# An encoder's state product in four column groups and its attention product in two row groups

## The chip, the cores and the metric

One NeuronCore of a Trainium2 chip runs the whole program. The metric is device microseconds of one execution, as the median of several. The engines are TensorE (matmuls; the profile calls them PE, and its loads of the stationary operand PEld), VectorE (DVE), ScalarE (ACT), GpSimd (POOL) and SyncE (SP, which issues transfers). They run side by side and wait for each other on semaphores. TensorE writes to PSUM, eight banks of 512 float32 per partition.

## The reference

The program is a chain of twelve blocks (attention, mixture-of-experts and quantised linear blocks) on 16 sequences of 256 tokens with 128 features. The change lies in one of them, an encoder of 8 layers with linear attention, 16 heads of 8 features:

```
q = phi(h @ wq + bq);  k = phi(h @ wk + bk);  v = h @ wv + bv       # phi = elu + 1, per head of 8
kv  = einsum('bshd,bshm->bhdm', k, v)                               # the state of a head, 8 x 8
z   = 1 / (einsum('bshd,bhd->bsh', q, k.sum(axis=1)) + 1e-6)
att = einsum('bshd,bhdm,bsh->bshm', q, kv, z)
h   = ln(h + att @ wo + bo)
h   = ln(h + gelu(h @ w1 + c1) @ w2 + c2)                           # w1: 128 -> 512
```

All of it is float32. A head's state needs only the products of its own 8 key features with its own 8 value features.

## The kernel before

The program is written out by hand, engine by engine: each of `att2_tensor`, `att2_vector`, `att2_scalar`, `att2_gpsimd` and `att2_sync` issues its engine's instructions for the encoder in a fixed order, and semaphores tie them together. The work is cut into 128 units (`U2` = 8 layers x 16 sequences). Unit `u` is sequence `u % 16` of layer `u // 16`. The loops run over steps `g`; a step holds parts of up to five units, so that one unit's attention runs beside another's wide layer.

TensorE's order within step `g` is: `sum_states(g-1)`, `project_q(g)`, `turn_xn2(g-4)`, `project_kv(g)`, `attend(g-1)`, `narrow(g-3)` for the first 128 tokens, `turn_xn1(g-2)`, half of `narrow` for the other 128, `turn_att(g-1)`, the other half, `project_out(g-1)`, `widen(g-2)`. These are lines 3164 to 3253.

The attention of a unit goes like this. `project_kv` (L3171) writes keys and values of 256 tokens to bank 1, and VectorE's `add_bias` (L3364) adds the biases and lays both out in SBUF, with a column of ones after the values. `map_k` (L3393) with ScalarE's `exps_k` (L3532) makes phi of the keys; `map_q` (L3387) makes phi of the queries. `sum_states` (L3180) multiplies, for each 128 tokens, the 128 key features (stationary) with 128 value features and the ones: all heads against all heads, 128 x 129, of which `mask_state` (L3355, L3356) keeps the blocks of the heads. This makes the state of 128 rows and 144 columns (128 values and 16 sums of keys, one per head). `attend` (L3188) multiplies the queries with it, twice 128 tokens by 144 columns, in bank 2 beside the state product. `divide` (L3372, L3374, L3379) divides by the sums; `turn_att` (L3197) transposes the result, ScalarE's `copy_att` (L3550) copies it to SBUF, and `project_out` (L3206, L3207) follows. `widen` (L3226) writes the wide layer's 512 features to banks 5 and 6, ScalarE's `gelu` (L3562) reads them, and `narrow` (L3239, L3241) comes back to 128.

A float32 matmul stands in the trace as two records, each with its own load; a float32 transpose is one.

Other stages use parts of the TensorE array as well, and their lines serve for comparison: L1538, L1620 (32 stationary columns, four column groups) and L1603 (32 rows, four row groups) in one attention block, L1981 and L1988 (32 rows, two row groups at a time) in another, L2413 (32 stationary columns, 36 moving) in a third. L1626, L1553, L1579 and L829 use the full array, L244 transposes.

Of the kernel before, what the change touches and what calls it, by code (L numbers as in the profile page):

```python
# [8 lines left out]
ACT = mybir.ActivationFunctionType  # L9
AX = mybir.AxisListType  # L10

P = 128
B, S, D = 16, 256, 128
N = B * S
TPC = 4
CH = TPC * P
NC = N // CH
QT = S // P
BPC = CH // S
H, HD = 16, 8  # L20
# [22 lines left out]
def tile(t):  # L43
    return slice(t * P, (t + 1) * P)


def tiles(ap, inner=P):
    return ap.rearrange("p (t d) -> p t d", d=inner)
# [97 lines left out]
def ln_stats(k, s, i, combined=0):  # L146

    V, ln = k.nc.vector, s.ln(i)
    src = k.chunk(i)
    stats, mean_var = k.sb(f"stats{ln % 2}", [P, TPC * 6]), k.sb(f"mean_var{ln % VAR_RING}", [P, TPC * 2])  # L150
    if s.idx:
        V.wait_ge(k.sem("x_done"), s.x0 - NC + i + 1)
    else:
        if i >= FIRST_CHUNKS:
            V.wait_ge(k.sem("x_loaded"), 16)
    if combined:
        V.wait_ge(k.sem("combined"), combined)
    for t in range(TPC):
        k.v.count(V.bn_stats(stats[:, t * 6:t * 6 + 6], src[:, tile(t)]))
    V.wait_ge(k.v.sem, k.v.n)  # L160
    for t in range(TPC):
        m = V.bn_aggr(mean_var[:, t * 2:t * 2 + 2], stats[:, t * 6:t * 6 + 6])
    m.then_inc(k.sem("ln_var"), 1)
# [351 lines left out]
for _name, _width in LAYER.items():  # L515
    LAYER_AT[_name] = (sum(LAYER[n] for n in LAYER_AT), _width)
LAYER_WIDTH = sum(LAYER.values())
ST = P + H


def encoder_layouts(f, rows):
    layers = []
    for n in range(L2):
        a = {k[len("L2_attn_"):]: v[n] for k, v in f.items() if k.startswith("L2_attn_") and v.shape[0] == L2}
        col = lambda v: v.reshape(-1, P).T
        part = {"wq": a["Wq"], "wkv": np.concatenate([a["Wk"], a["Wv"]], 1), "wo": a["Wo"], "w1": a["W1"],
                "w2": a["W2"].reshape(NF, P, D).transpose(1, 0, 2).reshape(P, -1),
                "bkv": rows(np.concatenate([a["bk"], a["bv"]])), "bq": col(a["bq"]), "bq1": col(a["bq"]), "bo": col(a["bo"]),
                "g1": col(a["g1"]), "be1": col(a["be1"]), "c2": col(a["c2"]), "g2": col(a["g2"]),
                "be2": col(a["be2"]), "c1": col(a["c1"])}  # L530
        layers.append(np.concatenate([part[k] for k in LAYER], 1))
    layers.append(np.zeros_like(layers[0]))
    feature = np.arange(P)
    return {
        "dram_layers": np.ascontiguousarray(np.stack(layers), dtype=np.float32),
        "own_head": np.ascontiguousarray(feature[:, None] // HD == feature[None, :] // HD, dtype=np.float32),
        "own_head16": np.ascontiguousarray(feature[:, None] // HD == np.arange(H)[None, :], dtype=np.float32),
        "L2_final": np.concatenate([rows(f["L2_attn_gf"]), rows(f["L2_attn_bef"])], 1),
    }

# [1358 lines left out]
def rows32(r):  # L1899
    return slice(32 * r, 32 * r + 32)  # L1900
# [1232 lines left out]


U2 = L2 * B
KV = 2 * P + 1
LOW, HIGH = slice(0, S), slice(S, 2 * S)


def layer_weights(k, u):  # L3140
    wt = k.sb(f"layer{u // B % 2}", [P, LAYER_WIDTH])
    return {name: wt[:, a:a + width] for name, (a, width) in LAYER_AT.items()}
# [7 lines left out]
def att2_tensor(k, s):  # L3150

    T = k.nc.tensor
# [21 lines left out]
    def sum_states(u):  # L3174
        kk, kv = k.sb(f"e2_k{u % 2}", [P, S]), k.sb(f"e2_kv{u % 2}", [P, QT * KV])
        T.wait_ge(k.sem("e2_qk"), u + 1)
        if u:
            T.wait_ge(k.sem("e2_att"), u)
        for t in range(QT):
            m = T.matmul(k.bank[2][:, 0:P + 1], kk[:, tile(t)], kv[:, t * KV + P:(t + 1) * KV],  # L3180
                         start=(t == 0), stop=(t == QT - 1))
        m.then_inc(k.sem("e2_summed"), 1)

    def attend(u):
        q, state = k.sb(f"e2_q{u % 2}", [P, S]), k.sb("e2_state", [P, ST])
        T.wait_ge(k.sem("e2_state"), u + 1)
        for t in range(QT):
            m = T.matmul(k.bank[2][:, P + 1 + t * ST:P + 1 + (t + 1) * ST], q[:, tile(t)], state[:, :], start=True, stop=True)  # L3188
        m.then_inc(k.sem("e2_attended"), 1)

    def turn_att(u):
# [77 lines left out]
    for g in range(LEAVE + 2 * NC):  # L3269
        if 1 <= g <= U2:  # L3270
            sum_states(g - 1)
# [8 lines left out]
        if 1 <= g <= U2:  # L3280
            attend(g - 1)
# [58 lines left out]
def att2_vector(k, s):  # L3340

    V, v = k.nc.vector, k.v
# [7 lines left out]
    def mask_state(u):  # L3350
        state = k.sb("e2_state", [P, ST])
        V.wait_ge(k.sem("e2_summed"), u + 1)
        if u:
            V.wait_ge(k.sem("e2_attended"), u)
        v.count(V.tensor_tensor(state[:, 0:P], k.bank[2][:, 0:P], k.w["own_head"][:, :], ALU.mult))  # L3355
        V.tensor_scalar(state[:, P:ST], k.w["own_head16"][:, :], k.bank[2][:, P:P + 1], None,  # L3356
                        ALU.mult).then_inc(k.sem("e2_state"), 1)

    def add_bias(u):
        w, kv = layer_weights(k, u), k.sb(f"e2_kv{u % 2}", [P, QT * KV])  # L3360
        V.wait_ge(k.sem("e2_kv_made"), u + 1)
        if u % B == 0:
            V.wait_ge(k.sem("e2_prepared"), u // B + 1)
        V.tensor_tensor(kv[:, :].rearrange("p (t n) -> p t n", t=QT)[:, :, 0:2 * P],  # L3364
                        k.bank[1][:, :].rearrange("p (t n) -> p t n", t=QT),
                        w["bkv"].unsqueeze(1).broadcast_to([P, QT, 2 * P]), ALU.add).then_inc(k.sem("e2_kv"), 1)

    def divide(u):
        den, att = k.sb("e2_den", [P, QT * H]), k.sb("e2_att", [P, S])
        sums = k.bank[2][:, P + 1:P + 1 + QT * ST].rearrange("p (t n) -> p t n", t=QT)  # L3370
        V.wait_ge(k.sem("e2_attended"), u + 1)
        v.count(V.tensor_scalar(den[:, :].rearrange("p (t h) -> p t h", t=QT), sums[:, :, P:ST], 1e-6, None, ALU.add))  # L3372
        V.wait_ge(v.sem, v.n)
        v.count(V.reciprocal(den[:, :], den[:, :]))  # L3374
        V.wait_ge(v.sem, v.n)
        if u:
            V.wait_ge(k.sem("e2_att_turned"), u)
        for t in range(QT):
            m = V.tensor_tensor(att[:, tile(t)].rearrange("p (h d) -> p h d", d=HD),  # L3379
                                sums[:, t, 0:P].rearrange("p (h d) -> p h d", d=HD),  # L3380
                                den[:, t * H:(t + 1) * H].unsqueeze(2).broadcast_to([P, H, HD]), ALU.mult)
        m.then_inc(k.sem("e2_att"), 1)

    def map_q(u):
# [4 lines left out]
    def map_k(u):  # L3389
        kk, exp_k, kv = k.sb(f"e2_k{u % 2}", [P, S]), k.sb("e2_exp_k", [P, S]), k.sb(f"e2_kv{u % 2}", [P, QT * KV])  # L3390
        V.wait_ge(k.sem("e2_exp_k"), u + 1)
        V.wait_ge(k.sem("e2_kv"), u + 1)
        V.scalar_tensor_tensor(out=tiles(kk[:, :]), in0=tiles(exp_k[:, :]), scalar=1.0,  # L3393
                               in1=kv[:, :].rearrange("p (t n) -> p t n", t=QT)[:, :, 0:P],
                               op0=ALU.min, op1=ALU.max).then_inc(k.sem("e2_qk"), 1)

    def add_bo(u):
# [57 lines left out]
        name_result_rows(k, s, 1)  # L3455
        name_and_combine(k, s, 0)
    for n in range(2):
        v.count(V.memset(k.sb(f"e2_kv{n}", [P, QT * KV])[:, :].rearrange("p (t n) -> p t n", t=QT)[:, :, 2 * P:KV], 1.0))
    ln_stats(k, s, 0, s.results0 + 1 if s.after_routed else 0)
    ln_apply(k, s, 0)  # L3460
    for g in range(LEAVE + 2 * NC):
# [4 lines left out]
        if g < U2:  # L3466
            add_bias(g)
        if 1 <= g <= U2:
            divide(g - 1)
# [19 lines left out]
        if g < U2:  # L3489
            mask_state(g)  # L3490
# [16 lines left out]
def att2_scalar(k, s):  # L3507

    A, a = k.nc.scalar, k.a
# [19 lines left out]
    def exps_k(u):  # L3529
        kv = k.sb(f"e2_kv{u % 2}", [P, QT * KV])  # L3530
        A.wait_ge(k.sem("e2_kv"), u + 1)
        A.activation(tiles(k.sb("e2_exp_k", [P, S])[:, :]), kv[:, :].rearrange("p (t n) -> p t n", t=QT)[:, :, 0:P],  # L3532
                     ACT.Exp, bias=k.neg_one[:, :]).then_inc(k.sem("e2_exp_k"), 1)

    def copy_h(u):
        w = layer_weights(k, u)
# [201 lines left out]
def laid_out(a):  # L3738

    f = {k: np.ascontiguousarray(v) for k, v in a.items()}  # L3740
    rows = lambda v: np.ascontiguousarray(np.broadcast_to(v.reshape(1, -1), (P, v.size)))
    w = {
        "L0_Wg": f["L0_ffn_Wg"],
        "L0_bg": rows(f["L0_ffn_bg"]),
        "L0_WeT": np.ascontiguousarray(f["L0_ffn_We"].transpose(2, 0, 1).reshape(D, -1)),
        "L0_be": f["L0_ffn_be"],
    }
    w.update(more_layouts(f, rows))
    w.update(expert_layouts(f, rows))
    w.update(encoder_layouts(f, rows))  # L3750
    for k in BF16_CONSTANTS:
        w[k] = w[k].astype(mybir.dt.np(BF16))
    return w
# [19 lines left out]
```

## Time and profile before

| | us |
|---|---|
| median of 3 runs (lowest, highest) | 3077.5 (3072.58, 3085.89) |
| profiled execution | 3081.6 |
| its span | 3080.1 |
| TensorE busy in the span | 2560.6 (83%), 25429 matmul records |
| VectorE, ScalarE, GpSimd busy | 2111.2, 1804.6, 1187.4 |

The profile is of one execution, its times in us from the span's start, those of single instructions in ns where it says mean. A row of the table of stretches gives for each engine the busy us and the number of records, then the granted clock of TensorE as a share of 2.4 GHz. A row of the chain of waits is a piece of the work that ended last: start, length, engine and line, and the number of records (x4); "issue" is time in which nothing that is shown was waited for. A row of the timeline is a run of like instructions of one engine: start, length to the end of the last, line, what is written from what, stationary shape (128*32: 128 rows, 32 columns), moving shape, number. The ends of matmuls are modelled and overlap. A row of the waits is: engine and line that waited, whom for, us in all, times, longest. A row of the groups is: line, shapes, number, busy us, mean ns, idle time before and its releaser.

### The profile page before, as it was taken

The numbers are of one execution on the slowest core, as the hardware profiler recorded it, in microseconds if no ns is written. First come the engines' busy times: TensorE is split into PE (matmuls) and PEld (weight loads), VectorE is DVE, ScalarE is ACT, GpSimd is POOL, SyncE is SP. The second block draws the span as 40 slices with busy tenths as digits, with TensorE's granted clock in tenths as the row PEclk, the third lists the DMA queues.
The fourth block names the chain that finished last, engine by engine and source line by source line (L and its number), as shares of the span: only waits on it lengthen the run. The fifth ranks groups of instructions, "written<-read, shape, count | busy, mean of one in ns | idle before, by whom it ended". The sixth has DMA issues, their size and how long they took to land.

```text
span 3080.1 us, 67851 instructions
## 1 busy us (share of the span) xinstructions
PE 2560.6 (83%) x25429; PEld 2023.0 (66%) x25429; DVE 2111.2 (69%) x7745; ACT 1804.6 (59%) x3508; POOL 1187.4 (39%) x1634
## 2 busy tenths in 40 slices
PE   7889988769598775779489999999999967783886
PEld 4466665447376554546479999999999855562555
DVE  6667767854377834844588888888888886345877
ACT  5344446424254332446379999999999854452553
POOL 4200003557423755655652222222222336556412
PEclk9799999869799787679799999999999987896997
DMA  9900000015110143235100000000000001341000
GB/s 238 283 12 3 3 3 1 20 59 147 55 40 4 47 127 97 86 98 169 42 22 13 2 13 13 1 13 13 1 13 1 1 2 42 120 148 33 23 3 29
DMA packets 148391, 157.20 MB, mean 51 GB/s; under 512 B 15586, under 2 KB 123747, under 8 KB 148067
## 3 DMA queue, kind: packets, MB, share of 16 engines
q1 hardware_dynamic: 119618, 78.14, 9.6%
q0 software_dynamic: 28448, 74.71, 7.9%
q8 instruction: 206, 3.38, 0.5%
q14 instruction: 119, 0.97, 0.1%
HBM read 77.79 MB, written 75.01 MB: 50 GB/s over the span
## 4 chain that ended last, share of the span: by engine, by line
PE 42%; DVE 11%; ACT 3%; issue 2%; POOL 2%; DMA 1%; POOLq 0%; DVEq 0%; ACTq 0%
PE banks L3226 7%; PE banks L3241 7%; PE banks L3171 3%; PE banks L3207 2%; PE banks L3180 2%; PE banks L3188 2%; PE banks L3206 2%; PE banks L3164 2%; PE banks L2726 1%; PE banks L3002 1%; PE banks L3003 1%; PE banks L3004 1%; PE banks L3013 1%; PE banks L3015 1%; POOL results L1439 1%
## 5 line engine op out<-in xcount | busy, mean ns | idle before, releaser
L3323 POOL TENSOR_SCALAR shared_floats<-shared_floats 128x2 f32<-128x2 f32 x256 | 57.6, 225 | 657.5 <-DVE shared_floats L3314 656.7
L3241 PE MATMUL banks<-layer,shared_floats 128*128 128x128 f32 x2048 | 291.2, 275 | 0.0
L3241 PEld LDWEIGHTS banks<-layer,shared_floats 128*128 128x128 f32 x2048 | 258.8, 192 | 0.0
L3226 PE MATMUL banks<-shared_floats,layer 128*128 128x256 f32 x1024 | 246.8, 385 | 0.0
L3562 ACT ACTIVATE shared_floats<-banks,layer 128x256 f32<-128x256 f32 x512 | 210.4, 471 | 52.2 <-PE banks L3226 52.2
L3226 PEld LDWEIGHTS banks<-shared_floats,layer 128*128 128x128 f32 x1024 | 188.1, 194 | 20.9
L3325 POOL TENSOR_TENSOR shared_floats<-shared_floats,neg_half 128x2 f32<-128x2 f32 x256 | 183.8, 718 | 21.3
L1359 POOL DMA_INDIRECT results<-shared_floats,e_token_rows x160 | 155.1, 969 | 90.1 <-issue 48.2
L3335 DVE TENSOR_SCALAR shared_floats<-banks,shared_floats 128x128 f32<-128x128 f32 x512 | 185.6, 404 | 4.0 <-POOL shared_floats L3325 4.0
L244 PE MATMUL banks<-ident,xn 128*128 128x128 f32 x320 | 68.2, 351 | 143.6 <-issue 82.9
L2131 DVE TENSOR_REDUCE shared_floats<-banks 128x2 f32<-128x512 f32 (+3 forms) x256 | 110.5, 483 | 97.4 <-PE banks L1995 96.1
L3311 DVE BATCH_NORM_STATS2 shared_floats<-banks 128x6 f32<-128x128 f32 x512 | 125.8, 287 | 62.5 <-PE banks L3241 59.6
L2236 ACT ACTIVATE shared_floats<-banks 128x480 f32<-128x480 f32 (+1 forms) x192 | 83.7, 488 | 139.3 <-PE banks L2002 139.3
L3556 ACT ACT_TABLE_LOAD x126 | 161.7, 1283 | 2.2
L3527 ACT ACT_TABLE_LOAD x126 | 161.7, 1283 | 2.2
L255 ACT COPY xnT<-banks 128x512 f32<-128x512 f32 x72 | 42.8, 595 | 196.5 <-PE banks L244 196.3
L2964 POOL DMA_INDIRECT bins<-xn,f_bin_row x128 | 126.2, 986 | 73.8 <-DVE f_bin_row L2871 38.8
L1981 PE MATMUL banks<-shared_floats 32*128 32x128 f32 (+3 forms) x1024 | 127.2, 364 | 31.7 <-DVE shared_floats L2131 24.1
L244 PEld LDWEIGHTS banks<-ident,xn 128*128 128x128 f32 x320 | 46.5, 178 | 161.6 <-issue 101.8
L1185 POOL DMA_INDIRECT bins<-xn,f_bin_row x128 | 127.3, 995 | 63.4 <-issue 34.0
L1439 POOL DMA_INDIRECT results<-bins,result_rows x128 | 127.1, 993 | 42.1 <-issue 36.7
L3042 DVE SCALAR_TENSOR_TENSOR shared_floats<-banks,expert_weights,shared_floats 128x512 f32<-128x512 f32 x92 | 68.7, 747 | 108.3 <-ACT shared_floats L3074 104.9
(398 smaller groups left out, 8022.2 us busy)
## 6 DMA issues: line engine op xcount, KB each, us to landing
bins<-zero SPq DMA_DIRECT2D x1, 18176.0 KB, 69.4
bins<-layer SPq DMA_DIRECT2D x16, 650.0 KB, 12.9
shared_floats<-bins SPq DMA_DIRECT2D x32, 325.0 KB, 3.5
expert_weights<-in_dram_experts SPq DMA_DIRECT2D x32, 312.0 KB, 3.1
results<-results SPq DMA_DIRECT2D x32, 256.0 KB, 3.2
layer<-in_dram_layers SPq DMA_DIRECT2D x8, 902.0 KB, 4.5
results<-zero SPq DMA_DIRECT2D x1, 4096.0 KB, 16.1
bins<-xn,f_bin_row POOLq DMA_INDIRECT x256, 2.3
```

What stands on the lines that cost most here:

```text
L1185: G.indirect_dma_start(k.bins[s.run], bass.IndirectOffsetOnAxis(bin_row[:, at:at + 1], 0), rows[:, at % TPC, :], None).then_inc(k.sem(f"f1 ...
L1359: G.indirect_dma_start(k.results[:, :], bass.IndirectOffsetOnAxis(token_rows(k, m)[:, t:t + 1], 0), expert_buffers(k, m)[4][:, tile(t)], N ...
L1439: G.indirect_dma_start(to, None, k.bins8[:, :], bass.IndirectOffsetOnAxis(rows[:, at:at + 1], 0)).then_inc(k.sem(f"results_in{n % 2}"), 16)
L1981: T.matmul(k.bank[4 + r % 2][:, at_a:at_a + wide_a], q_heads[rows32(r), blk * P:(blk + 1) * P], kk[rows32(r), half_a * BK + begin_a:half_a ...
L2964: G.indirect_dma_start(k.bins8[:, :], bass.IndirectOffsetOnAxis(bin_row[:, at:at + 1], 0), xn[:, at % TPC, :], None).then_inc(k.sem(f"f1_s ...
L3226: m = T.matmul(k.bank[5 + half][:, part], w["w1"][:, tile(n)], h1[:, :], start=True, stop=True)
L3241: m = T.matmul(to, hidden[:, n * S + t * P:n * S + (t + 1) * P], w["w2"][:, tile(n)], start=False, stop=(n == NF - 1), skip_group_check=True)
L3325: G.tensor_tensor(rstd[:, :], rstd[:, :], k.neg_half[:, 0:QT], ALU.pow).then_inc(k.sem(f"{name}_rstd"), 1)
L3335: m = V.tensor_scalar(xn[:, tile(t)], src[:, tile(t)], mean_var[:, t * 2:t * 2 + 1], rstd[:, t:t + 1], ALU.subtract, ALU.mult)
L3527: A.activation(exp_q[:, :], k.bank[0][:, LOW], ACT.Exp, bias=w["bq"]).then_inc(k.sem("e2_exp_q"), 1)
L3556: a.count(A.activation(spare[:, :], k.neg_one[:, :], ACT.Gelu))
L3562: m = A.activation(hidden[:, n * S:(n + 1) * S], k.bank[5 + half][:, part], ACT.Gelu, bias=w["c1"][:, n:n + 1])
```

## The change

`sum_states` becomes four products per 128 tokens: 32 key features (4 heads) with the 32 value features of the same heads and a column of ones, each into 32 partitions of bank 2 and thereby a column group of 32 of the array. The keys and values are laid out in eight groups of 32 features and a column of ones per 128 tokens (`GROUP`, `KV`, `keys`, `by_four`); `add_bias`, `map_k` and `exps_k` follow this layout. The state becomes 128 rows and 72 columns (`ST`): rows 0 to 63 hold the heads 0 to 7, rows 64 to 127 the heads 8 to 15, and a new constant `own_half` masks both. `attend` becomes two products per 128 tokens, each with 64 rows of queries and state, into banks 5 and 6; it waits for the GELUs that read these banks, and `divide` reads both banks. The product for a unit waits for the state of the unit before, where it waited for its quotients.

```diff
--- before.py
+++ after.py
@@ -515,7 +515,7 @@
 for _name, _width in LAYER.items():
     LAYER_AT[_name] = (sum(LAYER[n] for n in LAYER_AT), _width)
 LAYER_WIDTH = sum(LAYER.values())
-ST = P + H
+ST = P // 2 + H // 2
 
 
 def encoder_layouts(f, rows):
@@ -535,6 +535,8 @@
         "dram_layers": np.ascontiguousarray(np.stack(layers), dtype=np.float32),
         "own_head": np.ascontiguousarray(feature[:, None] // HD == feature[None, :] // HD, dtype=np.float32),
         "own_head16": np.ascontiguousarray(feature[:, None] // HD == np.arange(H)[None, :], dtype=np.float32),
+        "own_half": np.ascontiguousarray(feature[:, None] // HD % (H // 2) == np.concatenate(
+            [np.arange(P // 2) // HD, np.arange(H // 2)])[None, :], dtype=np.float32),
         "L2_final": np.concatenate([rows(f["L2_attn_gf"]), rows(f["L2_attn_bef"])], 1),
     }
 
@@ -3133,8 +3135,18 @@
 
 
 U2 = L2 * B
-KV = 2 * P + 1
+GROUP = 32 + 1
+KV = 8 * GROUP
 LOW, HIGH = slice(0, S), slice(S, 2 * S)
+
+
+def keys(kv):
+
+    return kv[:, 0:QT * 4 * GROUP].rearrange("p (g n) -> p g n", n=GROUP)[:, :, 0:32]
+
+
+def by_four(ap):
+    return ap[:, :].rearrange("p (g n) -> p g n", n=32)
 
 
 def layer_weights(k, u):
@@ -3175,17 +3187,26 @@
         kk, kv = k.sb(f"e2_k{u % 2}", [P, S]), k.sb(f"e2_kv{u % 2}", [P, QT * KV])
         T.wait_ge(k.sem("e2_qk"), u + 1)
         if u:
-            T.wait_ge(k.sem("e2_att"), u)
+            T.wait_ge(k.sem("e2_state"), u)
         for t in range(QT):
-            m = T.matmul(k.bank[2][:, 0:P + 1], kk[:, tile(t)], kv[:, t * KV + P:(t + 1) * KV],
-                         start=(t == 0), stop=(t == QT - 1))
+            for r in range(4):
+                m = T.matmul(k.bank[2][rows32(r), 0:GROUP], kk[:, t * P + 32 * r:t * P + 32 * (r + 1)],
+                             kv[:, (4 * QT + 4 * t + r) * GROUP:(4 * QT + 4 * t + r + 1) * GROUP],
+                             start=(t == 0), stop=(t == QT - 1), skip_group_check=True)
         m.then_inc(k.sem("e2_summed"), 1)
 
     def attend(u):
         q, state = k.sb(f"e2_q{u % 2}", [P, S]), k.sb("e2_state", [P, ST])
         T.wait_ge(k.sem("e2_state"), u + 1)
+        if u:
+            T.wait_ge(k.sem("e2_att"), u)
+        if u >= 2:
+            T.wait_ge(k.sem("e2_gelu"), 2 * (u - 1))
         for t in range(QT):
-            m = T.matmul(k.bank[2][:, P + 1 + t * ST:P + 1 + (t + 1) * ST], q[:, tile(t)], state[:, :], start=True, stop=True)
+            for half in range(2):
+                rows = slice(P // 2 * half, P // 2 * (half + 1))
+                m = T.matmul(k.bank[5 + half][:, t * ST:(t + 1) * ST], q[rows, tile(t)], state[rows, :], start=True, stop=True,
+                             skip_group_check=True)
         m.then_inc(k.sem("e2_attended"), 1)
 
     def turn_att(u):
@@ -3352,8 +3373,11 @@
         V.wait_ge(k.sem("e2_summed"), u + 1)
         if u:
             V.wait_ge(k.sem("e2_attended"), u)
-        v.count(V.tensor_tensor(state[:, 0:P], k.bank[2][:, 0:P], k.w["own_head"][:, :], ALU.mult))
-        V.tensor_scalar(state[:, P:ST], k.w["own_head16"][:, :], k.bank[2][:, P:P + 1], None,
+        own, half = k.w["own_half"], P // 2
+        v.count(V.tensor_tensor(state[:, 0:half].rearrange("p (r d) -> p r d", d=32),
+                                k.bank[2][:, 0:32].unsqueeze(1).broadcast_to([P, 2, 32]),
+                                own[:, 0:half].rearrange("p (r d) -> p r d", d=32), ALU.mult))
+        V.tensor_scalar(state[:, half:ST], own[:, half:ST], k.bank[2][:, 32:GROUP], None,
                         ALU.mult).then_inc(k.sem("e2_state"), 1)
 
     def add_bias(u):
@@ -3361,24 +3385,28 @@
         V.wait_ge(k.sem("e2_kv_made"), u + 1)
         if u % B == 0:
             V.wait_ge(k.sem("e2_prepared"), u // B + 1)
-        V.tensor_tensor(kv[:, :].rearrange("p (t n) -> p t n", t=QT)[:, :, 0:2 * P],
-                        k.bank[1][:, :].rearrange("p (t n) -> p t n", t=QT),
-                        w["bkv"].unsqueeze(1).broadcast_to([P, QT, 2 * P]), ALU.add).then_inc(k.sem("e2_kv"), 1)
+        V.tensor_tensor(kv[:, :].rearrange("p (s t g n) -> p s t g n", s=2, t=QT, n=GROUP)[:, :, :, :, 0:32],
+                        k.bank[1][:, :].rearrange("p (t s g n) -> p s t g n", t=QT, s=2, n=32),
+                        w["bkv"].rearrange("p (s g n) -> p s g n", s=2, n=32).unsqueeze(2).broadcast_to([P, 2, QT, 4, 32]),
+                        ALU.add).then_inc(k.sem("e2_kv"), 1)
 
     def divide(u):
         den, att = k.sb("e2_den", [P, QT * H]), k.sb("e2_att", [P, S])
-        sums = k.bank[2][:, P + 1:P + 1 + QT * ST].rearrange("p (t n) -> p t n", t=QT)
+        sums = k.banks[:, 5 * CH:7 * CH].rearrange("p (s n) -> p s n", s=2)
         V.wait_ge(k.sem("e2_attended"), u + 1)
-        v.count(V.tensor_scalar(den[:, :].rearrange("p (t h) -> p t h", t=QT), sums[:, :, P:ST], 1e-6, None, ALU.add))
+        v.count(V.tensor_scalar(den[:, :].rearrange("p (t s h) -> p s t h", t=QT, s=2),
+                                sums[:, :, 0:QT * ST].rearrange("p s (t n) -> p s t n", t=QT)[:, :, :, P // 2:ST], 1e-6,
+                                None, ALU.add))
         V.wait_ge(v.sem, v.n)
         v.count(V.reciprocal(den[:, :], den[:, :]))
         V.wait_ge(v.sem, v.n)
         if u:
             V.wait_ge(k.sem("e2_att_turned"), u)
         for t in range(QT):
-            m = V.tensor_tensor(att[:, tile(t)].rearrange("p (h d) -> p h d", d=HD),
-                                sums[:, t, 0:P].rearrange("p (h d) -> p h d", d=HD),
-                                den[:, t * H:(t + 1) * H].unsqueeze(2).broadcast_to([P, H, HD]), ALU.mult)
+            m = V.tensor_tensor(att[:, tile(t)].rearrange("p (s h d) -> p s h d", s=2, d=HD),
+                                sums[:, :, t * ST:t * ST + P // 2].rearrange("p s (h d) -> p s h d", d=HD),
+                                den[:, t * H:(t + 1) * H].rearrange("p (s h) -> p s h", s=2).unsqueeze(3).broadcast_to(
+                                    [P, 2, H // 2, HD]), ALU.mult)
         m.then_inc(k.sem("e2_att"), 1)
 
     def map_q(u):
@@ -3390,8 +3418,7 @@
         kk, exp_k, kv = k.sb(f"e2_k{u % 2}", [P, S]), k.sb("e2_exp_k", [P, S]), k.sb(f"e2_kv{u % 2}", [P, QT * KV])
         V.wait_ge(k.sem("e2_exp_k"), u + 1)
         V.wait_ge(k.sem("e2_kv"), u + 1)
-        V.scalar_tensor_tensor(out=tiles(kk[:, :]), in0=tiles(exp_k[:, :]), scalar=1.0,
-                               in1=kv[:, :].rearrange("p (t n) -> p t n", t=QT)[:, :, 0:P],
+        V.scalar_tensor_tensor(out=by_four(kk), in0=by_four(exp_k), scalar=1.0, in1=keys(kv),
                                op0=ALU.min, op1=ALU.max).then_inc(k.sem("e2_qk"), 1)
 
     def add_bo(u):
@@ -3455,7 +3482,7 @@
         name_result_rows(k, s, 1)
         name_and_combine(k, s, 0)
     for n in range(2):
-        v.count(V.memset(k.sb(f"e2_kv{n}", [P, QT * KV])[:, :].rearrange("p (t n) -> p t n", t=QT)[:, :, 2 * P:KV], 1.0))
+        v.count(V.memset(k.sb(f"e2_kv{n}", [P, QT * KV])[:, :].rearrange("p (g n) -> p g n", n=GROUP)[:, :, 32:GROUP], 1.0))
     ln_stats(k, s, 0, s.results0 + 1 if s.after_routed else 0)
     ln_apply(k, s, 0)
     for g in range(LEAVE + 2 * NC):
@@ -3529,8 +3556,7 @@
     def exps_k(u):
         kv = k.sb(f"e2_kv{u % 2}", [P, QT * KV])
         A.wait_ge(k.sem("e2_kv"), u + 1)
-        A.activation(tiles(k.sb("e2_exp_k", [P, S])[:, :]), kv[:, :].rearrange("p (t n) -> p t n", t=QT)[:, :, 0:P],
-                     ACT.Exp, bias=k.neg_one[:, :]).then_inc(k.sem("e2_exp_k"), 1)
+        A.activation(by_four(k.sb("e2_exp_k", [P, S])), keys(kv), ACT.Exp, bias=k.neg_one[:, :]).then_inc(k.sem("e2_exp_k"), 1)
 
     def copy_h(u):
         w = layer_weights(k, u)

```

## Rows read from the trace of the kernel before

**Rows 1.** Stretches of the encoder: us, busy of PE, PEld, DVE, ACT, POOL, clock, DMA.

```profile
1506.00:1608.00 102.00, 86.24 (x539) 77.68 (x540) 86.47 (x354) 72.34 (x134) 65.05 (x90) 0.91 0.10 27
1608.00:2415.00 807.00, 803.10 (x5567) 739.21 (x5567) 657.78 (x2494) 753.10 (x1391) 201.71 (x429) 1.00 0.03 8
2415.00:2500.00 85.00, 74.40 (x514) 67.55 (x512) 75.87 (x330) 69.02 (x128) 29.61 (x57) 1.00 0.00 1
```

**Rows 2.** Chain of waits, one unit in the middle of the encoder.

```profile
2001.61 0.45 PE banks L3180 x4
...
2003.57 0.49 PE banks L3188 x4
...
2006.50 0.02 issue
2006.52 0.33 PE banks L3206
...
2007.40 1.73 PE banks L3226 x8
```

**Rows 3.** Timeline of the same unit, all engines.

```profile
2000.84 1.64 ACT L3562 ACTIVATE shared_floats<-banks,layer 128x256 f32<-128x256 f32 x4 [0.39 <-PE banks L3226]
...
2002.57 0.47 ACT L3523 ACTIVATE shared_floats<-banks,layer 128x256 f32<-128x256 f32 x1
...
2003.41 0.65 PE L3188 MATMUL banks<-shared_floats 128*128 128x144 f32 x4
...
2003.67 0.68 DVE L3364 TENSOR_TENSOR shared_floats<-banks,layer 128x512 f32<-128x512 f32 x1
...
2004.88 0.49 DVE L3379 TENSOR_TENSOR shared_floats<-banks,shared_floats 128x128 f32<-128x128 f32 x2
...
2005.59 0.56 ACT L3545 ACTIVATE shared_floats<-banks,layer 128x256 f32<-128x256 f32 x1
...
2005.67 0.38 PE L3197 MATMUL banks<-ident,shared_floats 128*128 128x128 f32 x2
...
2006.09 0.37 ACT L3550 COPY shared_floats<-banks 128x256 f32<-128x256 f32 x1
```

**Rows 4.** Groups of VectorE in 1608 to 2415.

```profile
L3379 DVE TENSOR_TENSOR shared_floats<-banks,shared_floats 128x128 f32<-128x128 f32 x214 | 52.2, 286 | 3.7
...
L3355 DVE TENSOR_TENSOR shared_floats<-banks,own_head 128x128 f32<-128x128 f32 x107 | 31.3, 292 | 44.0 <-PE banks L3180 44.0
```

**Rows 5.** Waits, 2425 to 2500.

```profile
PEld banks L3197 <- DVE shared_floats L3379: 11.1, 8, 1.5
```

**Rows 6.** Timeline of TensorE in an attention block with tiled products.

```profile
865.41 0.77 PE L1620 MATMUL banks<-shared_floats 128*32 128x128 f32 x32
866.12 0.49 PE L1626 MATMUL banks<-shared_floats 128*128 128x128 f32 x2
866.54 1.09 PE L1603 MATMUL banks<-shared_floats 32*128 32x128 f32 x32
867.56 0.71 PE L1553 MATMUL banks<-L_wqkvo,xnT 128*128 128x128 f32 x4
...
870.85 1.09 PE L1603 MATMUL banks<-shared_floats 32*128 32x128 f32 x32
871.87 0.66 PE L244 MATMUL banks<-ident,xn 128*128 128x128 f32 x4
872.37 0.96 PE L1579 MATMUL banks<-own_head,shared_floats 128*128 128x16 f32 x8
```

**Rows 7.** Timeline of TensorE around a product in column groups, cut at 2878.07.

```profile
2877.61 0.39 PE L829 MATMUL banks<-weightT,shared_floats 128*128 128x128 f32 x2
2877.92 0.34 PE L2413 MATMUL banks<-shared_floats 128*32 128x36 f32 x16
```

**Rows 8.** Timeline of loads for products in two row groups at a time.

```profile
176.25 0.30 PEld L1988 LDWEIGHTS banks<-shared_floats 32*128 32x128 f32 x4
...
176.54 0.19 PEld L1981 LDWEIGHTS banks<-shared_floats 32*128 32x128 f32 x2
```

## Prediction

> **What bounds the kernel now.** I read the table of stretches first [rows 1]. The encoder fills 1506 to 2500 us, and in its middle, 1608 to 2415, TensorE is busy 803.1 of 807 us at a granted clock of 1.00 (2.4 GHz), VectorE 657.8 and ScalarE 753.1. Before and after that stretch TensorE has 15.8 idle us of 102 and 10.6 of 85. Each unit (one sequence in one layer) runs the line of `mask_state` once, and that line stands 107 times in the middle stretch [rows 4]: 107 of the 128 units, 807 / 107 = 7.54 us each.
>
> The chain of waits [rows 2] shows what a unit's 7.5 us are made of: TensorE's own records, one after the other. A float32 matmul is two records (two matmuls of `sum_states`, L3180, are x4). A record costs its moving columns: 129 columns 0.45 / 4 = 0.11 us, 144 columns 0.49 / 4 = 0.12, 256 columns 1.73 / 8 = 0.22. One place is no work: "issue" 0.02, then a first record of L3206 that takes 0.33 where 0.11 is usual, so TensorE waits 0.24 us per unit for the copied attention.
>
> The timeline [rows 3] closes the loop. The attention transposes (L3197) run from 2005.67 to 2006.05; ScalarE's copy of them (L3550) starts at 2006.09, 0.04 later, and lasts 0.37; L3206 follows. So everything that TensorE does ahead of L3197 sets when the copy starts, and so the unit's length. ScalarE is close behind: the instruction before the copy (L3545) ends at 2006.15, so a shorter TensorE chain would soon meet ScalarE. VectorE has time: the quotients (L3379) end at 2005.37.
>
> **The change part by part.** *State product.* It takes out 4 records of 129 columns, 0.45 us, and puts in 8 matmuls, 16 records, with 32 stationary and 33 moving columns in four column groups. The nearest rows are L2413's, 128x32 stationary and 36 moving, also four groups [rows 7]: the first 16 records take 0.34 us to the modelled end of the last. That is a quarter of what they would take one by one, so the groups do run side by side.
>
> But a column-group product follows a full-array one here and is followed by one, and the trace shows what this costs. L829's two records start at 2877.61 and would be over at 2877.83 (2 x 0.11); L2413 starts at 2877.92: 0.09 us in which nothing is loaded ahead. On the way out, L1620's 32 records start at 865.41 and last 0.77 by their modelled end, 866.18; the full-array L1626 starts 0.06 earlier, at 866.12 [rows 6]. L1626's two records then take 0.42 until L1603, a row-group product, starts, where 0.22 is usual. The 0.20 more are that same 0.09 and 0.11 for a load of 128 weight columns that was not done ahead. Within one mode the load is hidden: in [rows 2] the records follow at their columns' price.
>
> So the block becomes 0.09 (in) + 0.34 - 0.06 (16 records and out) + 0.11 (project_q's load, now bare) = 0.48 against 0.45. The finest reading of the same rows gives 0.46; I take **+0.02 us**, with ends 0.00 and +0.06.
>
> *Attention product.* It takes out 4 records of 144 columns, 0.49 us, and puts in 4 matmuls, 8 records, with 64 rows, 128 stationary and 72 moving columns in two row groups. No row has 64 rows; the nearest have 32. Two row groups load side by side: a pair takes 0.19 us [rows 8], as one load does, and two pairs 0.30, so one pair follows another after 0.11. A load takes its 128 columns whatever its rows, so halving the rows saves no loading: four pairs, 4 x 0.11 = 0.44. The last pair then streams 72 columns, 72 / 144 x 0.12 = 0.06. In and out cost 0.09 each, and the transposes behind (L3239) load bare: L244's four records, right behind row groups, take 0.50 where 4 x 0.11 is usual, so 0.06. Sum 0.09 + 0.44 + 0.06 + 0.09 + 0.06 = 0.74 against 0.49: **+0.25 us**. As a check, L1603's 8 waves by this rule are 8 x 0.11 + 0.03 + 0.09 = 1.00, and L1603 to L1553 is 1.02 [rows 6]. Ends: +0.20, and +0.69 if the two halves took turns (8 loads, 0.44 more).
>
> The TensorEngine Tiling (Array Packing) page of the Trainium skill, Theoretical Speedup, promises up to 4x for a small dimension of at most 32 and up to 2x for at most 64. By it the two products would shrink by 0.34 and 0.25 us. That result is a rival below; for the groups running side by side the trace agrees (0.34 us for L2413's 16 records).
>
> *Waits of `attend`.* The new wait for the GELUs is over early: L3562 ends at 2002.48, the product starts at 2003.41, later still after the change, and `narrow`, next in the queue, waits for the same GELUs anyway. The waits on `e2_att` and `e2_state` come behind a `turn_att` that has waited for more already. Cost 0; a late GELU would hold `narrow` as now.
>
> *VectorE and ScalarE.* `add_bias` (0.68 us from 2003.67, before the quotients) writes runs of 32 instead of 256, `divide` reads two banks, `map_k` and `exps_k` read runs of 32. The nearest row for short runs is L3379: 128 elements in runs of 8 take 286 ns, and L3355's 128 in one run 292 [rows 4], so runs cost nothing there. I take 0, and keep the end that `add_bias` doubles (+0.68). `mask_state` does 64 and 8 elements instead of 128 and 16, a gain of under 0.1 us in an engine that waits 44.0 / 107 = 0.41 us ahead of that line. The attention product ends some 0.1 us later than before, still under `add_bias`. The 16 columns of ones are set once; `own_half` (37 KB) is one more load at the start. Both 0.
>
> *Units outside the middle.* In the last units TensorE waits for the quotients at L3197, 11.1 us in 8 waits [rows 5]; 0.27 us more on TensorE vanishes in 1.4. The first ones have idle TensorE time too. I take 0 for these 21 units; the other end is 21 x 0.27 = 5.7 us.
>
> **Sum.** 0.02 + 0.25 = 0.27 us x 107 = 28.9 us. The profiled execution took 3081.6 us (span 3080.1), 4.1 over the median and inside the three runs; on it the sum is 3110.5, on the median 3077.5 it is **3106.5 us**. With the ends 0.20 to 0.37 per unit and the 5.7 the forecast's own range is 3098 to 3123.
>
> **Rivals.**
> *Loads run ahead across the switch (faster).* Then the state product would take 0.14, the attention product 0.44: TensorE gains 0.36. ScalarE stops that: its first instruction of the unit (L3523, 2002.57) starts 0.09 after the GELUs' end, at best 0.1 earlier than that end as elsewhere, and the copy 0.06 before L3545's end. So 0.14 to 0.24 is left, 0.19 x 107 = 20 us: 3057. By the page's 4x and 2x the 0.59 per unit meets the same ScalarE limit, so also 3057. It decides as soon as 0.05 us per unit is gained net. Against it stand three switches in [rows 6, 7], each with the same 0.09.
> *Hidden by the wait at L3206 (no change).* The 0.24 swallows most of 0.27: 0.03 x 107 = 3 us, 3081. Against: the copy starts 0.04 us behind the transposes, so the wait moves with them.
> *The halves take turns (slower still).* 0.71 x 107 = 76: 3154. Against: the pairs in [rows 8].
> *VectorE becomes the bound.* `add_bias` doubled ends the quotients 0.68 later; 0.46 of that is free (2005.37 against L3197's new load at 2005.83). 0.22 more per unit: 0.49 x 107 = 52, 3130. Against: [rows 4].
>
> **How the numbers follow.** Forecast 0.72, faster 0.07, hidden 0.07, halves in turn 0.06, VectorE 0.05, the rest 0.03. A measurement of this kernel tells 0.5% (15 us) from no change. Slower by more than that: 0.72 + 0.06 + 0.05 and part of the rest, 0.84; within it 0.08; faster 0.08. The range 3088 to 3135 holds the forecast and VectorE's case and leaves out the other three (0.20).
>
> **What would show it.** A unit of 7.8 us in the middle; about 0.3 us from the last L3226 record to the first group record, which now starts with its own load; L3164 0.02 later in the unit, L3239 0.27 later; 2048 more matmul records (16 x 128) than 25429; the wait at L3206 still about 0.2. Wrong it is if L3164's load starts right behind the last group matmul, if the second half's loads stand 0.1 us behind the first's, or if L3197 waits for L3379 in the middle.

## The result, and the profile after

The changed kernel takes 3101.9 us (median of 10 runs, 3094.75 to 3113.38) against 3074.4 for the kernel before (10 runs, 3071.29 to 3085.89): 27.5 us more, a ratio of 1.0087 with a 95% interval of 1.0068 to 1.0105. The forecast was 28.9 us more. The profiled executions (3081.6 us before, 3099.7 now) differ by 18 us only: in them the encoder is 27.5 us longer from its first unit to its last, and the stages outside it, which the change leaves as they were, happen to be 9.6 us shorter together.

The stretches come first: the middle of the encoder again holds TensorE busy throughout, 834.54 us of 838, at a granted clock of 1.00 (us, then busy of PE, PEld, DVE, ACT and POOL, clock, DMA).

```profile
1602.00:2440.00 838.00, 834.54 (x7307) 697.99 (x7308) 654.01 (x2504) 761.00 (x1398) 203.32 (x431) 1.00 0.03 8
```

So the longer unit is not a waiting TensorE; it stands in TensorE's own records. The chain of waits shows one unit (L3193 is the state product, L3176 `project_q`, L3183 `project_kv`, L3208 the attention product, L3260 the transpose with which `narrow` begins behind it, L3227 `project_out`).

```profile
2001.75 0.26 PE banks L3193 x16
2002.02 0.63 PE banks L3176 x2
...
2002.86 0.87 PE banks L3183 x4
2003.73 0.60 PE banks L3208 x8
2004.33 0.26 PE banks L3260
...
2006.92 0.02 issue
2006.93 0.33 PE banks L3227
...
2007.82 1.73 PE banks L3247 x8
```

Read it against [rows 2] and two more pieces of the same unit before, `project_q` (L3164) and the transpose behind the attention product (L3239):

```profile
2002.05 0.43 PE banks L3164 x2
...
2004.06 0.11 PE banks L3239
```

The state product itself shrinks, 0.26 us where 0.45 stood, and the two records behind it grow: `project_q` has 0.63 where its two 256-column records had 0.43. Together +0.01. The attention product has 0.60 for 0.49, and the one transpose behind it 0.26 for 0.11. Together +0.26. The wait ahead of `project_out`, 0.02 and 0.22, is as before.

Why the neighbours grow, the timeline shows (start, length to the modelled end of the last).

```profile
2000.94 0.81 PE L3247 MATMUL banks<-shared_floats,layer 128*128 128x256 f32 x3
...
2001.68 0.22 PEld L3193 LDWEIGHTS banks<-shared_floats 128*32 128x32 f32 x16 [0.33 <-issue]
...
2001.94 0.30 PEld L3176 LDWEIGHTS banks<-shared_floats,layer 128*128 128x128 f32 x2
2001.94 0.70 PE L3176 MATMUL banks<-shared_floats,layer 128*128 128x256 f32 x2
...
2002.70 1.03 PE L3183 MATMUL banks<-layer,shared_floats 128*128 128x256 f32 x4
...
2003.66 0.52 PEld L3208 LDWEIGHTS banks<-shared_floats 64*128 64x128 f32 x8 [0.33 <-issue]
2003.66 0.67 PE L3208 MATMUL banks<-shared_floats 64*128 64x72 f32 x8
...
2004.26 0.14 PEld L3260 LDWEIGHTS banks<-ident,shared_floats 128*128 128x128 f32 x1
2004.26 0.33 PE L3260 MATMUL banks<-ident,shared_floats 128*128 128x128 f32 x1
...
2006.09 0.38 PE L3218 MATMUL banks<-ident,shared_floats 128*128 128x128 f32 x2
...
2006.51 0.37 ACT L3576 COPY shared_floats<-banks 128x256 f32<-128x256 f32 x1 [0.20 <-PE banks L3218]
```

The load queue is idle for 0.33 us ahead of the first load of the state product and again ahead of that of the attention product, waiting for nothing that is shown ("issue"). On the way out the first load of L3176 and its first matmul start at the same instant, 2001.94, and those of L3260 at 2004.26: these loads have not run ahead. The three L3247 records begin at 2000.94 at 0.216 each; without a switch the next would start at 2001.59, and the group's first load stands at 2001.68, the forecast's 0.09. The four L3183 records end their columns at 2003.57 by the same count, and the first load of the row groups stands at 2003.66, 0.09 again. The attention copy (L3576) still starts 0.04 us behind the transposes (2006.09 + 0.38 to 2006.51), and this time ScalarE is recorded as idle for it.

The length of a unit is the distance from its first attention transpose to the next unit's, averaged over units 21 to 110. It was 7.527 us and is 7.795, so +0.268. The 100 intervals from unit 16 to unit 116 take 779.5 us instead of 752.7; the 27 at the two ends take 239.6 instead of 238.9. The trace has 27477 matmul records where it had 25429, the 2048 more that were forecast.

VectorE's groups in the middle show that the new layout costs next to nothing (mean ns behind the busy time): `add_bias` in runs of 32 keeps its 691 ns (L3364 before, L3388 now), a quotient has 285 for 286, and the mask of 64 columns takes 224 for 292.

```profile
L3364 DVE TENSOR_TENSOR shared_floats<-banks,layer 128x512 f32<-128x512 f32 x107 | 74.0, 691 | 42.3 <-PE banks L3171 42.3
```

```profile
L3388 DVE TENSOR_TENSOR shared_floats<-banks,layer 128x512 f32<-128x512 f32 x107 | 73.9, 691 | 65.4 <-PE banks L3183 64.7
...
L3406 DVE TENSOR_TENSOR shared_floats<-banks,shared_floats 128x128 f32<-128x128 f32 x214 | 52.1, 285 | 3.7
...
L3377 DVE TENSOR_TENSOR shared_floats<-banks,own_half 128x64 f32<-128x64 f32 x108 | 24.2, 224 | 28.0 <-PE banks L3193 27.9
```

### The profile page after: what moved, and what is told of

It reads as the page before. It is cut to its first block, busy times and chain, and to the rows that moved or that the text cites. A ratio compares the mean times of both kernels' runs of the same rounds, so it can differ in the third digit from the quotient of the medians.

```text
span 3098.1 us, 72075 instructions
## 1 busy us (share of the span) xinstructions
PE 2577.9 (83%) x27477; PEld 1960.3 (63%) x27477; DVE 2103.4 (68%) x7745; ACT 1810.1 (58%) x3508; POOL 1188.6 (38%) x1634
## 4 chain that ended last, share of the span: by engine, by line
PE 43%; DVE 10%; ACT 3%; POOL 2%; issue 2%; DMA 1%; POOLq 0%; ACTq 0%; DVEq 0%
PE banks L3262 7%; PE banks L3247 7%; PE banks L3183 3%; PE banks L3176 2%; PE banks L3208 2%; PE banks L3228 2%; PE banks L3227 2%; PE banks L2728 2%; PE banks L3004 1%; PE banks L3260 1%; PE banks L3005 1%; PE banks L3006 1%; PE banks L3015 1%; PE banks L3017 1%; POOL results L1441 1%
## 5 line engine op out<-in xcount | busy, mean ns | idle before, releaser
L3262 PEld LDWEIGHTS banks<-layer,shared_floats 128*128 128x128 f32 x2048 | 265.9, 195 | 0.0
L3247 PE MATMUL banks<-shared_floats,layer 128*128 128x256 f32 x1024 | 246.3, 384 | 0.0
L3247 PEld LDWEIGHTS banks<-shared_floats,layer 128*128 128x128 f32 x1024 | 187.9, 194 | 20.9
```

Source lines behind the costliest of these rows:

```text
L3247: m = T.matmul(k.bank[5 + half][:, part], w["w1"][:, tile(n)], h1[:, :], start=True, stop=True)
L3262: m = T.matmul(to, hidden[:, n * S + t * P:n * S + (t + 1) * P], w["w2"][:, tile(n)], start=False, stop=(n == NF - 1), skip_group_check=True)
```

## The experiments

The theory is that of the forecast: TensorE pays 0.09 us each time its tiling changes, and a load that was hidden comes to light; the narrower products save as much in the state product and too little in the attention product. Each kernel is measured against runs of the kernel before taken beside it: 3076.8 us for the row groups with one mask, the halved `narrow` and the two other orders, 3075.7 for the rest. Unit lengths are worked out as above.

**The two halves of the change alone.** The column groups, with the attention product of the kernel before (the lines with a minus are the changed kernel's, here and in the next diff):

```diff
-                m = T.matmul(k.bank[5 + half][:, t * ST:(t + 1) * ST], q[rows, tile(t)], state[rows, :], ...
+            m = T.matmul(k.bank[2][:, P + 1 + t * ST:P + 1 + (t + 1) * ST], q[:, tile(t)], state[:, :], ...
```

> Only the state product is in four column groups; the attention product is full-array with 144 columns in bank 2 again. Theory (the switches of tiling cost what the narrower work saves, and most is lost in the row groups): the state block grows by 0.02 us a unit, 0.02 x 107 units = 2 us, so 3074 to 3079, no change that can be told. Rival (the loss comes from the new layout of keys and values on VectorE and ScalarE, which this kernel keeps): all of the 27 us, about 3101.

Measured: 3077.6 us, ratio 1.0006 (0.9990 to 1.0023), unit 7.537 us, +0.010. Its chain has the same pieces as the changed kernel for the state product and the old price for the attention product (L3202). The layout, which this kernel keeps, costs nothing: the rival falls.

```profile
2005.12 0.26 PE banks L3193 x16
2005.38 0.63 PE banks L3176 x2
...
2007.09 0.49 PE banks L3202 x4
```

The row groups, with the state product and the layout of the kernel before:

```diff
-            for r in range(4):
-                m = T.matmul(k.bank[2][rows32(r), 0:GROUP], kk[:, t * P + 32 * r:t * P + 32 * (r + 1)], ...
+            m = T.matmul(k.bank[2][:, 0:P + 1], kk[:, tile(t)], kv[:, t * KV + P:(t + 1) * KV], ...
...
+        for begin in (0, half):
+            rows = slice(begin, begin + half)
+            v.count(V.tensor_tensor(state[rows, 0:half], k.bank[2][rows, rows], own[rows, 0:half], ALU.mult))
```

> Only the attention product is in two row groups, with 72 columns in banks 5 and 6; the state product and the layout of keys and values are as before (the mask takes its two halves in two instructions). Theory: 0.25 us a unit more between project_kv and narrow, 0.25 x 107 = 27 us, about 3101. Rival (layout): no change, 3074.

Measured: 3111.1 us, ratio 1.0111 (1.0088 to 1.0134), 35 us more, 8 more than expected. The unit is as expected, 7.783 us, +0.257, and the chain (L3182 state product, L3196 attention product, L3248 the transpose) has it in the same two pieces:

```profile
2001.74 0.45 PE banks L3182 x4
...
2003.70 0.60 PE banks L3196 x8
2004.30 0.26 PE banks L3248
```

The middle units give 0.010 + 0.257 = 0.267 for the two halves, against 0.268 for both together. The other 8 us stand in the 27 intervals at the ends, 247.5 us instead of 238.9. This kernel has one mask instruction more on VectorE than the changed one; so I took that away:

```diff
-        for begin in (0, half):
-            rows = slice(begin, begin + half)
-            v.count(V.tensor_tensor(state[rows, 0:half], k.bank[2][rows, rows], own[rows, 0:half], ALU.mult))
+        v.count(V.tensor_tensor(state[:, 0:half], k.bank[2][:, 0:half], own[:, 0:half], ALU.mult))
```

> The row groups alone again, but with one mask instruction instead of two (the upper 64 rows of the state then take the wrong columns), so VectorE has as many instructions as in the changed kernel. Theory (the first and last units follow VectorE, and 8 us of the rows-alone kernel came from its extra mask instruction): 0.257 x 107 = 27 us, 3100 to 3105. Rival (the row groups cost in the first and last units too): 3108 to 3112.

Measured: 3103.0 us, ratio 1.0071 (1.0045 to 1.0096). The unit is 7.783 us again, and the ends are back at 240.2 us. So 7 us came from one short VectorE instruction (L3367, 223 ns a piece, 6.0 us for 27 units) where TensorE waits for VectorE.

**The price of a switch by itself.** One small product more, ahead of the state product of the kernel before, once in a column group and once in the full array:

```diff
+        T.matmul(k.bank[2][rows32(0), 420:453], kk[:, 0:32], kv[:, 0:33], start=True, stop=True, ...
```

> The kernel before with one small product more per unit, ahead of the state product, whose result nobody reads: 128 x 32 stationary in one column group, 33 moving columns (two records). Theory (a switch drains the array and bares the loads): 0.09 in, load 0.03, two records 0.06, 0.09 out, 0.11 for the bare load of the state product, less nothing hidden: 0.35 to 0.38 us a unit, times 107 is 37 to 41 us, 3111 to 3115. Rival (loads run ahead across the switch): 0.06 us, 6 us, 3081.

```diff
+        T.matmul(k.bank[2][:, 420:453], kk[:, 0:P], kv[:, 0:33], start=True, stop=True, ...
```

> The same small product in the full array: 128 x 128 stationary, 33 moving columns, four times the weights of the probe in a column group. Theory: no switch, two records bound by their loads of 128 columns, 2 x 0.11 = 0.22 us a unit, 24 us, 3098, so less than the probe in a group. Rival (the work counts, and loads run ahead in any mode): not less than the probe in a group.

Measured: the probe in a group 3121.3 us, ratio 1.0149 (1.0130 to 1.0169), unit +0.375 us. The probe in the full array 3102.2 us, 1.0100 (1.0078 to 1.0121), unit +0.223. A quarter of the weights costs 1.7 times as much. The chains, first that of the group and then that of the full array (L3179 the probe, L3181 the state product behind it, 0.45 without a probe), show where:

```profile
2004.35 0.18 PE banks L3179 x2
2004.53 0.64 PE banks L3181 x4
```

```profile
2002.86 0.14 PE banks L3179 x2
2003.01 0.53 PE banks L3181 x4
```

Behind the group the same four full-array records take 0.19 us more than their 0.45. Loads that ran ahead across the switch would have made the probe cost some 0.06; this rival falls. The whole times exceed the expectations (46 us for 37 to 41, 26 for 24), since these probes also cost in the first and last units: 250.9 and 245.5 us for 238.9.

**What a saving on TensorE could bring.** The kernel before without half of `narrow`:

```diff
-    def narrow(u, t, begin=0, end=NF):
+    def narrow(u, t, begin=0, end=2):
...
-            narrow(g - 3, 1, 0, NF // 2)
+            narrow(g - 3, 1, 0, 1)
...
-            narrow(g - 3, 1, NF // 2, NF)
+            narrow(g - 3, 1, 1, 2)
```

> The kernel before without half of the narrow product (8 of its 16 records per unit, so its result lacks half of the hidden features); the rest is unchanged. Theory (ScalarE is close behind TensorE, so that a saving on TensorE brings at most 0.14 to 0.24 us a unit): 15 to 26 us off in the middle of the encoder, 3050 to 3061. Rival (TensorE alone sets the unit): 8 x 0.11 = 0.89 us, 95 us off, 2981.

Measured: 3064.0 us, ratio 0.9961 (0.9937 to 0.9985), 13 us off; the unit 7.421 us, 0.106 less, for 0.89 us of TensorE work. That is far from the rival's 95 us and a little under the theory's 15 to 26. The waits of 1700 to 2400 (us in all, times, longest) and the chain of one unit say who took over:

```profile
PEld banks L3206 <- ACT shared_floats L3550: 53.5, 93, 0.6
...
PEld banks L3197 <- DVE shared_floats L3379: 36.6, 94, 0.5
```

```profile
2006.09 0.44 PE banks L3180 x4
2006.53 0.45 PE banks L3164 x2
...
2007.01 0.47 ACT shared_floats L3523
...
2010.58 0.27 ACT shared_floats L3550
```

TensorE now waits 0.39 us each time for the quotients and 0.58 for the copy. The chain is ScalarE's from its first instruction of the unit (L3523) to the copy (L3550). So work taken out of `narrow` brings about 0.11 us a unit, 11 us in all, where the theory had at most 0.14 to 0.24. What the faster rival was worth stays open: `narrow` stands beside ScalarE's chain, but the state product (L3180) and `project_q` (L3164) stand in it, and no kernel here has the two together shorter.

**Another order.** If the unit is TensorE's records plus the wait for the copy, the copy has to come sooner:

```diff
-        if g < U2:
-            project_kv(g)
-        if 1 <= g <= U2:
-            attend(g - 1)
         if 3 <= g < U2 + 3:
-            narrow(g - 3, 0)
+            narrow(g - 3, 0, 0, 1)
+        if 1 <= g <= U2:
+            attend(g - 1)
+        if g < U2:
+            project_kv(g)
+        if 3 <= g < U2 + 3:
+            narrow(g - 3, 0, 1, NF)
...
+        if 1 <= g <= U2:
+            turn_att(g - 1)
         if 3 <= g < U2 + 3:
             narrow(g - 3, 1, 0, NF // 2)
-        if 1 <= g <= U2:
-            turn_att(g - 1)
...
-        if g < U2:
-            add_bias(g)
         if 1 <= g <= U2:
             divide(g - 1)
+        if g < U2:
+            add_bias(g)
...
-        if 2 <= g < U2 + 2:
-            copy_h1(g - 2)
         if 1 <= g <= U2:
             copy_att(g - 1)
+        if 2 <= g < U2 + 2:
+            copy_h1(g - 2)
```

> The kernel before in another order: TensorE multiplies queries and state before project_kv, behind a quarter of narrow, and transposes the quotients before narrow's second half; VectorE divides before it adds the biases; ScalarE copies the attention before h1. No instruction more or less. Theory (the unit is TensorE's records plus the 0.24 us that it waits for the copied attention): the copy comes in time, 0.13 to 0.24 us a unit less, 3050 to 3062. Rival (ScalarE or VectorE takes over at once, or keys come late for the exponentials): 3070 to 3080.

Measured: 3056.9 us, ratio 0.9932 (0.9912 to 0.9951), 20 us off; unit 7.357 us, 0.170 less. In its chain `project_out` (L3206) follows the work before it without an "issue" and takes 0.11; what is left is 0.07 ahead of `narrow` (L3239 with 0.18), which now begins sooner.

```profile
2000.93 0.89 PE banks L3241 x8
2001.82 0.11 PE banks L3206
...
2005.31 0.18 PE banks L3239
2005.49 0.22 PE banks L3241 x2
2005.72 0.49 PE banks L3188 x4
```

The timeline shows what those 0.07 are (L3564 the GELUs, L3358 the end of the mask, L3188 the attention product):

```profile
2003.82 1.27 ACT L3564 ACTIVATE shared_floats<-banks,layer 128x256 f32<-128x256 f32 x3
...
2004.91 0.23 DVE L3358 TENSOR_SCALAR shared_floats<-own_head,banks 128x16 f32<-128x16 f32 x1
...
2005.16 0.14 PEld L3239 LDWEIGHTS banks<-ident,shared_floats 128*128 128x128 f32 x1
...
2005.45 0.55 PEld L3188 LDWEIGHTS banks<-shared_floats 128*128 128x128 f32 x4
```

The first load of `narrow`, which waits for the GELUs, starts 0.07 us after their end (2005.09), and so it does in every unit from 1700 to 2400. The state is ready at 2005.14, 0.31 ahead of the attention product's first load, so that product does not wait for it.

And the same order with the column groups, which is the edit above on the first kernel of this section:

> The other order and the state product in four column groups, attention product in the full array. Theory: as the order alone, and the state is ready some 0.15 us earlier for the attention product that now follows sooner: 3048 to 3062, equal to the order alone or better by up to 10 us. Rival (the switches cost as much as in any place): 2 us more than the order alone.

Measured: 3058.1 us, ratio 0.9938 (0.9915 to 0.9962); unit 7.356 us, and 7.357 without the groups. Equal to the order alone, one of the two outcomes that the theory left open, and not the 2 us more of the rival; between these two the whole times, with their intervals of some 0.4%, do not decide. But the theory's reason, the earlier state, does not hold. VectorE's wait for the state, ahead of the mask, is gone in the waits of 1700 to 2400 (0.2 us in all; it is 17.2 over 95 units in the order alone):

```profile
DVE shared_floats L3371 <- PE banks L3193: 0.2, 1, 0.2
```

It gains nothing, since the attention product did not wait for the state. The switches cost nothing for another reason: the transposes behind `project_q` start 0.013 us later with the groups, and the first load of `narrow` stands 0.07 us behind the GELUs in both kernels, 1.324 us after the start of the last record of `widen`.

Both beat the kernel before and the changed one.

## Why the prediction was right

*The loop.* Everything ahead of the attention transposes sets the unit: shown. The copy follows them by 0.04 us before and after, the wait ahead of `project_out` did not shrink, and 0.010 to 0.375 us of added TensorE time in five kernels came out in the unit one for one with the chain's pieces (+0.01, +0.26, +0.37, +0.22). The rival "hidden by the wait" falls with that, and the other order shows the wait from the other side.

*State product, +0.02.* +0.01 by the chain, +0.010 by the unit of the kernel with the columns alone. The four groups run side by side as L2413's do.

*Attention product, +0.25.* +0.26 by the chain, +0.257 by the unit. The first row of its kind, with 64 rows, agrees with the estimate from 32 rows: the eight loads take 0.52 us to the end of the last, so pairs at (0.52 - 0.19) / 3 = 0.11. "The halves take turns" is out.

*Switches.* 0.09 us on the way in and a bare load on the way out, for the columns and for the rows; the probes show the price without the work. That is what the Key Properties section of the TensorEngine Tiling (Array Packing) page of the Trainium skill says of a change of tiling mode in one line, that it drains TensorE; the 0.09 us are this trace's. The speedups of the same page, up to 4x and up to 2x, did not come: the chain has the state product at 0.26 for 0.45 and the attention product at 0.60 for 0.49.

*VectorE and ScalarE, 0.* The mean durations above, and the columns alone.

*Units outside the middle, 0.* +0.7 us in the changed kernel, so the sum holds, but its reason covers only half of it, and the 0.7 are 1.8 more in the first 16 intervals and 1.1 less in the last 11: that they cancel is luck. What stands between `project_kv` and `turn_att` does vanish there (the rows with one mask: +1.3 us over 27 intervals), as the forecast had it. What delays the state product does not: the full-array probe costs 6.6 us there, 0.24 for each of 27, no less than in the middle. The chain of the kernel before, in one of its last units, shows why:

```profile
2474.44 0.44 PE banks L3197 x2
...
2477.96 0.46 PE banks L3180 x4
...
2478.44 0.29 DVE shared_floats L3355
...
2482.93 0.29 DVE shared_floats L3379
...
2483.27 0.44 PE banks L3197 x2
```

From the transposes it runs over the state product (L3180) to the mask and on along VectorE to the quotients; the attention product (L3188) is not in it. The column groups escape because their result is ready earlier: in the middle VectorE's wait ahead of the mask goes from 0.41 us to 27.9 / 108 = 0.26, and the kernel with the columns alone has 237.7 us at the ends for 238.9.

*The sum.* 0.27 x 107 = 28.9 was 0.268 a unit, 26.8 for 100 intervals and 0.7 at the ends, 27.5. The medians differ by 27.5 too, but their interval is 21 to 32 us, so the agreement to a tenth is chance. The 3106.5 should read 3106.4 (3077.5 + 28.9), and the upper end of 0.37 us a unit is not added up from terms that the forecast shows. Smaller than thought is the limit that ScalarE sets for work taken out of `narrow`, 0.11 us a unit; the 0.14 to 0.24 that the forecast gave to the faster rival no run shows.

## What to carry to other kernels

Price a tiled product by what stands around it: here a change of tiling cost 0.09 us on the way in and left the next load unhidden on the way out, and in the trace this cost stands in the neighbours' rows, not in the product's own. Halving the rows saved no load time (0.11 us for a pair of 64 rows, against 0.12 for a whole record before), so a product whose loads take as long as its columns gains nothing from row groups; where the loads shrink too (32 stationary columns) the switches may still take it all. And before making an engine's work smaller, find the wait in its loop: here there were 0.24 us of waiting per unit, and a change of order won 0.17 of them, where the column groups won nothing, the row groups lost 0.26 and half of `narrow` less won 0.11.

## What the runs showed of the hardware that was not expected

The result of the column groups is ready sooner than that of the full-array product, though the work behind it starts later. Counted from the start of the last record of `widen`, the same in every unit of the middle to some 0.01 us, the mask starts after 0.71 us where it was 0.86, and the transposes behind `project_q` (L3274) after 1.107 where it was 1.094. The 16 records of the state product start 0.31 us after that record (L3247) and are over in 0.33.

In the other order neither side counts: there the attention product does not wait for the state, and the wait of `narrow` for the GELUs covers the later start.
